# GpSimd sums the weights of two chunks over the keys in attention 2, TensorE multiplies the sum with ones once

## Chip, cores and metric

The kernel runs on one core of a Trainium2 chip. The metric is the device time of one execution in microseconds (us); lower is better. Engine names in the profile: PE is TensorE, PEld its weight loads, DVE is VectorE, ACT is ScalarE, POOL is GpSimd, SP is SyncE, which issues every transfer.

## What is computed

32 signals of 80000 samples become 626 frames of 128 coefficients each (an MDCT). Then, per batch of 626 rows:

```python
h  = mdct(x)                                  # (32, 626, 128)
a  = layernorm(h)
Q1, K1, V1 = heads(a)                         # 4 heads of 32
local = merge(softmax(top5(Q1 K1^T / sqrt(32))) V1) @ Wo1.T + bo1
Q2, K2, V2 = heads(local)
glob  = merge(softmax(Q2 K2^T / sqrt(32)) V2) @ Wo2.T + bo2
h  = h + layernorm(a + glob) * gamma + beta
n  = layernorm(h); m = (layernorm(n) * ln_g + ln_b) @ attn_w.T + attn_b + n
y  = gelu(m @ fc1[e].T + b1) @ fc2[e].T + b2  # expert e fixed by position
h  = h + gelu(y @ next_w.T + next_b)
```

## The kernel before

A batch has 626 rows, five tiles of up to 128 (`NT`). Every engine runs its own program, written out by hand and joined by semaphores. One pass of the loop is one value of `it`; it has a phase X and a phase Y, each of 20 slots (five tiles of rows by four heads). `Plan` says what each slot holds, and every engine walks the slots in the same order, so on each engine the order is fixed.

In phase X the score tiles of attention 1 of batch `it` are made (`score`, two matmuls a slot, L572 and L573), and VectorE finds the eight largest of each row (L800). In phase Y the score tiles of attention 2 of batch `it - 1` are made, and VectorE takes each row's maximum (L803). From these VectorE makes a bound per row (`limits`), TensorE turns it into a row (`rows1`, `rows2`), and SP copies it into `stack`, so that a second product with keys on the partitions (`turn`, L586) gives scores minus bound. ScalarE takes the exponent into `prob` (L713), a ring of six blocks.

A block is one tile of keys by one chunk of queries by four heads, 128 x 4 x 256 numbers (chunks 0 and 1 have 256 queries, chunk 2 has 114). There are 15 blocks per attention, five for each chunk. `values` (L606, L610) multiplies a block with the values, four matmuls, one for each head, and with ones, four more, which sum the weights over the keys. Both add up over the five blocks of a chunk in one PSUM bank, `product`. ScalarE copies it out (`copy_out`, L723), VectorE takes reciprocals (L864) and the product `attnT` (L869). For attention 1 VectorE masks each block before (L850). Attention 2 of batch `it - 2` has its exponents and values in X and the first slots of Y, attention 1 of batch `it` in Y and the first slots of the next X.

`value_slot` says in which slot a block's values stand: blocks 0 and 1 of a chunk together, blocks 2 to 4 together, each `VALUE_LAG` slots after the last exponent of the group. In attention 2 the groups of chunks 0 and 1 stood in slots 7, 11, 13 and 17, those of chunk 2 in slots 19 and 21 (slot 1 of Y).

`JOBS` gives VectorE small work in given slots: `limits1` and `limits2` (two parts each, part 1 for the last tile), and `stats_h`, `stats_hh`, `stats_h2` (L881), the statistics for layer norms. It is done after the slot's maximum. The Gelus of ScalarE stand in slot 0 of Y. `UNITS` gives TensorE the projections: q and k of attention 2 in slots 7, 8, 11, 12 of X (`q2`, `k2`), the turning of `x1` in slots 3 and 4 of Y, of `nrm` in slots 4 and 5 of X, the expert's `up` in X and `down` in Y. `q` and `k` are split by ScalarE and VectorE into two halves `hi` and `lo` (L894) and sent to `stack` by SP in `send_stack`, 12 transfers for q and 12 for k (L486); q waits for the third of the four parts in the order q0, k0, q1, k1, that is for slot 11 of X.

GpSimd does the layer norms in the order of `body`: `biased` (adds a bias to `z`), `front` (norm of batch `it + 1`, giving `x1` and `hx`, which SP stores to `spill`), `final` (L1021), `residual` and `post` (giving `nrm`). `ring` has three PSUM banks, used by `turn` and all projections in turn.

## Time and profile before

| | |
|---|---|
| median of 3 runs (lowest to highest) | 2966.74 us (2966.38 to 2972.26) |
| profiled execution, its span | 2967.65 us, 2965.6 us |
| PE busy | 2663.4 us (90%), 26322 matmuls |
| DVE busy | 2158.2 us (73%) |
| ACT busy | 1717.4 us (58%) |
| POOL busy | 1192.2 us (40%) |
| mean granted clock of TensorE | 0.934 |

Busy time is the union of an engine's instructions. The page's shares are of the whole span, the windows below split them by phase. A pipelined matmul's own duration is longer than the distance from one to the next; the distance is what it costs. An idle time in brackets names what ended it.

### The profile page before, as it was taken

Reading aid. Unit: us, or ns where it says so; the run is one execution under the profiler, and the core shown is the slowest. Engines: PE = TensorE matmul, PEld = TensorE weight load, DVE = VectorE, ACT = ScalarE, POOL = GpSimd, SP = SyncE. Lnnn points to the kernel's source line nnn. Section 1 sums busy time; section 2 is a strip of 40 time slices with the busy share of each in tenths; the row PEclk is TensorE's granted clock in tenths of the full one; section 3 lists DMA queues with packets and bytes.
Section 4 is the critical chain, followed back from the end, with each engine's and each line's share of the span. In section 5 each row is a group of like instructions: output and inputs, shape, how many; then the busy total and the mean of one; then the engine's idle time right before and its main releaser. Section 6 shows DMA issues by size and latency. Waiting matters only on the chain.

```text
span 2965.6 us, 69575 instructions
## 1 busy us (share of the span) xinstructions
PE 2663.4 (90%) x26322; PEld 1994.2 (67%) x26322; DVE 2158.2 (73%) x3794; ACT 1717.4 (58%) x3390; POOL 1192.2 (40%) x2059
## 2 busy tenths in 40 slices
PE   4788999999999999999999999998999999999875
PEld 3466766677776677677667667676777766776653
DVE  2678777777877777787777788777778777777630
ACT  1344666665566666556666565666556666655543
POOL 3114333344533344553334454333445433443323
PEclk6789999999999999999999999999999999999987
DMA  2222333233233323223332323332332333222120
GB/s 70 66 69 75 80 80 86 75 79 83 75 85 80 83 73 82 79 73 85 88 79 75 82 75 80 84 88 70 83 79 73 85 80 85 73 75 66 41 53 30
DMA packets 123451, 224.03 MB, mean 76 GB/s; under 512 B 31120, under 2 KB 51152, under 8 KB 123088
## 3 DMA queue, kind: packets, MB, share of 16 engines
q1 hardware_dynamic: 123120, 219.58, 28.3%
q8 instruction: 212, 3.47, 0.5%
q14 instruction: 119, 0.97, 0.1%
HBM read 49.22 MB, written 31.23 MB: 27 GB/s over the span
## 4 chain that ended last, share of the span: by engine, by line
PE 63%; DVE 11%; POOL 9%; ACT 7%; issue 7%; SPq 2%; DMA 1%; POOLq 0%; DVEq 0%; ACTq 0%
PE ring L586 12%; PE product L606 9%; PE product L610 8%; PE scores L572 5%; PE ring L673 5%; PE ring L648 5%; PE scores L573 4%; PE ring L677 4%; DVE prob L850 3%; DVE most L803 3%; PE ring L656 2%; PE ring L626 2%; SPq L486 2%; DVE stage L864 2%; POOL xf L961 2%
## 5 line engine op out<-in xcount | busy, mean ns | idle before, releaser
L713 ACT ACTIVATE prob<-ring 128x512 f32<-128x512 f32 (+3 forms) x1600 | 891.1, 591 | 351.4 <-PE ring L586 278.3
L800 DVE MAX8 top<-scores 128x8 f32<-128x626 f32 (+1 forms) x640 | 510.7, 807 | 453.1 <-PE scores L573 452.6
L803 DVE TENSOR_REDUCE most<-scores 128x1 f32<-128x626 f32 (+1 forms) x640 | 499.9, 795 | 110.4 <-PE scores L573 109.0
L850 DVE SCALAR_TENSOR_TENSOR prob<-prob 128x1024 f32<-128x1024 f32 (+3 forms) x480 | 537.0, 1125 | 6.6 <-ACT prob L713 6.5
L606 PE MATMUL product<-prob,val 128*32 128x256 f32 (+1 forms) x7680 | 529.3, 347 | 2.0 <-DVE prob L850 1.8
L610 PE MATMUL product<-prob,ones 128*32 128x256 f32 (+1 forms) x7680 | 518.5, 342 | 0.0
L1021 POOL TENSOR_TENSOR gz<-gz,h_old 128x640 f32<-128x640 f32 x32 | 49.3, 1539 | 863.6 <-ACT gz L747 863.6
L606 PEld LDWEIGHTS product<-prob,val 128*32 128x32 f32 (+1 forms) x7680 | 206.0, 110 | 167.7 <-ACT prob L713 45.5
L610 PEld LDWEIGHTS product<-prob,ones 128*32 128x32 f32 (+1 forms) x7680 | 241.0, 111 | 112.1 <-issue 2.8
L864 DVE RECIPROCAL stage<-stage 128x128 f32<-128x128 f32 (+1 forms) x320 | 278.3, 902 | 36.8 <-ACT stage L723 36.8
L723 ACT COPY stage<-product 128x512 f32<-128x512 f32 (+1 forms) x192 | 96.9, 504 | 274.8 <-PE product L610 274.8
L938 POOL TENSOR_TENSOR part<-stat 128x5 f32<-128x5 f32 x96 | 76.9, 801 | 420.4 <-DVE stat L881 420.0
L586 PE MATMUL ring<-stack1a 104*128 104x256 f32 (+3 forms) x960 | 216.6, 334 | 29.6 <-ACT prob L713 16.2
L586 PE MATMUL ring<-stack1b 104*128 104x256 f32 (+3 forms) x960 | 213.1, 330 | 23.0 <-ACT prob L713 15.1
L894 DVE TENSOR_TENSOR lo<-full,hi 128x242 fp32r<-128x242 f32 (+1 forms) x256 | 145.9, 570 | 108.0 <-ACT full L736 95.8
L586 PEld LDWEIGHTS ring<-stack1a 104*128 104x128 f32 (+1 forms) x960 | 151.3, 204 | 94.8 <-issue 32.6
L586 PEld LDWEIGHTS ring<-stack1b 104*128 104x128 f32 (+1 forms) x960 | 148.9, 201 | 85.5 <-issue 32.0
L586 PE MATMUL ring<-stack2b 104*128 104x256 f32 (+3 forms) x960 | 191.5, 317 | 1.2 <-DMA stack2b<-limit_row 1.2
L586 PE MATMUL ring<-stack2a 104*128 104x256 f32 (+3 forms) x960 | 189.4, 314 | 0.5 <-ACT full L736 0.4
L673 PE MATMUL ring<-xaT,expert 128*128 128x242 f32 (+1 forms) x512 | 184.2, 443 | 1.8 <-ACT prob L713 0.3
L985 POOL TENSOR_TENSOR hh<-xf,hxp 128x640 f32<-128x640 f32 x32 | 51.7, 1615 | 331.3 <-ACT xf L425 331.3
L586 PEld LDWEIGHTS ring<-stack2b 104*128 104x128 f32 (+1 forms) x960 | 138.9, 190 | 49.6 <-issue 35.6
(141 smaller groups left out, 5359.0 us busy)
## 6 DMA issues: line engine op xcount, KB each, us to landing
spill<-hx SPq DMA_DIRECT2D x32, 640.0 KB, 2.9
hxp<-spill SPq DMA_DIRECT2D x32, 640.0 KB, 4.0
stack1a<-hi SPq DMA_DIRECT2D x256, 78.2 KB, 2.1
stack1b<-hi SPq DMA_DIRECT2D x256, 78.2 KB, 2.1
stack2a<-hi SPq DMA_DIRECT2D x256, 78.2 KB, 2.1
stack2b<-hi SPq DMA_DIRECT2D x256, 78.2 KB, 2.1
expert<-experts SPq DMA_DIRECT2D x32, 514.5 KB, 3.5
h_old<-h SPq DMA_DIRECT2D x32, 320.0 KB, 2.7
```

The lines of the kernel that those rows point to most:

```text
L572: pe.matmul(scores[0:m, k % 2, S0:S1], q, kk[:, 0:N0], start=True, stop=True)
L586: mm = pe.matmul(ring[0:m, at, x * n_c:(x + 1) * n_c], both[:, 1, h, j * P:j * P + m], both[:, 0, h, lo_c:lo_c + n_c], start=True, stop=True)
L606: pe.matmul(product[h * DK:(h + 1) * DK, 0, 0:n_c], val[a][0:m, j, h * DK:(h + 1) * DK], weights[:, h, :], start=(j == 0), stop=False)
L610: mm = pe.matmul(product[h * DK:(h + 1) * DK, 1, 0:n_c], ones[0:m, :], weights[:, h, :], start=False, stop=(j == NT - 1))
L648: mm = pe.matmul(o[:, 0:n_c], w, src[:, lo_c:lo_c + n_c], start=True, stop=True)
L673: mm = pe.matmul(o[:, 0:n_c], expert[:, k * P:(k + 1) * P], xaT[:, lo_c:lo_c + n_c], start=True, stop=True)
L713: act.activation(prob[0:m, plan.place_in(phase, b, BLOCKS, RING), heads[0]:heads[-1] + 1, 0:n_c], ring[0:m, n % BANKS, 0:len(heads) * n_c] ...
L800: dve.max(top[0:m, k, :], src).then_inc(scores_free, 1)
L803: dve.tensor_reduce(most[0:m, k:k + 1], src, AX.X, ALU.max, negate=True).then_inc(scores_free, 1)
L850: dve.scalar_tensor_tensor(here, here, KEPT, here, ALU.is_ge, ALU.mult).then_inc(masked, 1)
L864: dve.reciprocal(here[:, 1, at:at + size], here[:, 1, at:at + size]).then_inc(inverse_found, 1)
L894: dve.tensor_tensor(lo[:, w, lo_c:lo_c + n_c], full[:, (n - 1) % 2, 0:n_c], hi[:, w, lo_c:lo_c + n_c].bitcast(F32), ALU.subtract).then_inc ...
```

## The change

For chunks 0 and 1 of attention 2 the ones matmuls of each block go. GpSimd adds the five blocks of a chunk element by element into `total`, four additions of 128 x 1024, and TensorE multiplies `total` with ones once per chunk, after the last block's values. `total` is one buffer, so the second chunk's first addition waits until the first chunk's sum was used (`summed`). `block_done` is now told by the values alone; the exponent that overwrites a block waits for its addition (`added`) as well. `add_up` stands in GpSimd's order between `biased` and `front`. The values of attention 2 stand one slot later: 8, 12, 14, 18, and 0 and 2 of Y. SP stores `spill` after the q and k of attention 2 and the first limits. Some of VectorE's jobs change slots: `limits1` part 1 from 19 of X to 4 of Y, `limits2` part 1 from 19 of Y to 1 of X, `stats_hh` from 11 to 9 and `stats_h2` from 17 to 16 of Y; `rows2` part 1 goes from 2 to 3 of X. `xaT` and `yT` share the buffer of `nrmT`, which makes room for `total`.

```diff
@@ -79,7 +79,7 @@
         X: {
             0: [("mdct", 1, 0)],
             1: [("mdct", 1, 1)],
-            2: [("rows2", -2, 1)],
+            3: [("rows2", -2, 1)],
             4: [("turn_n", -3, 0)],
             5: [("turn_n", -3, 1)],
             6: [("mix", -3, 0)],
@@ -123,23 +123,23 @@
     GROUP_END = (1, 1, 4, 4, 4)
 
     MASK_LAG = 1
-    VALUE_LAG = (2, 3)
+    VALUE_LAG = (3, 3)
 
     OUT_LAG = 1
     INVERSE_LAG = (3, 3, 4)
 
     JOBS = {
         X: {
+            1: [("limits2", -2, 1)],
             3: [("stats_h", 1, 0)],
             15: [("limits1", 0, 0)],
-            19: [("limits1", 0, 1)],
         },
         Y: {
             0: [("gelus", -3, 0)],
-            11: [("stats_hh", -2, 0)],
+            4: [("limits1", 0, 1)],
+            9: [("stats_hh", -2, 0)],
             15: [("limits2", -1, 0)],
-            17: [("stats_h2", -2, 0)],
-            19: [("limits2", -1, 1)],
+            16: [("stats_h2", -2, 0)],
         },
     }
 
@@ -221,6 +221,19 @@
                     if self.place_in(q, m, per, ring) == self.place_in(phase, n, per, ring):
                         return per * self.t_before(j, q) + m + 1
         return 0
+    def last_user(self, it, back, phase, b):
+        if b >= RING:
+            return phase, it.index - back, b - RING
+        j, q = it.index - back, phase
+        while j >= -1:
+            j, q = (j, 0) if q == 1 else (j - 1, 1)
+            if j >= -1 and self.t_exists(j, q):
+                for m in range(BLOCKS - 1, -1, -1):
+                    if self.place_in(q, m, BLOCKS, RING) == self.place_in(phase, b, BLOCKS, RING):
+                        return q, j, m
+        return None
 
     def slot_units(self, it, phase, slot):
         return [u for u in self.UNITS[phase].get(slot, []) if self.has(it, u[1])]
@@ -291,6 +304,8 @@
         top = sb("top", [P, TILES, 8])
         most = sb("most", [P, TILES])
         prob = sb("prob", [P, RING, H, 256])
+        total = sb("total", [P, H, 256])
         stage = sb("stage", [P, 2, 2, 256])
         attnT = [sb(f"attnT{a}", [P, C]) for a in (1, 2)]
         hh = sb("hh", [P, NT, D])
@@ -299,10 +314,10 @@
         xf = sb("xf", [P, NT, D])
         nrm = sb("nrm", [P, NT, D])
         nrmT = sb("nrmT", [P, CP])
-        xaT = sb("xaT", [P, C])
+        xaT = yT = nrmT
         expert = sb("expert", [P, experts.shape[2]])
         gT = sb("gT", [P, KH, C])
-        yT = sb("yT", [P, C])
         z = sb("z", [P, NT, D])
         gz = sb("gz", [P, NT, D])
         stat = sb("stat", [P, 3, NT, 6])
@@ -329,6 +344,8 @@
         scores_full, scores_free = sem("scores_full"), sem("scores_free")
         masked = sem("masked")
         block_done = sem("block_done")
+        added = sem("added")
+        summed = sem("summed")
         product_full, product_free = sem("product_full"), sem("product_free")
         inverse_found = sem("inverse_found")
         divided = sem("divided")
@@ -380,6 +397,10 @@
 
         def chunk_number(it, phase, n, back=0):
             return it.at(lambda j: 3 * plan.t_before(j - back, phase) + n)
+        def additions(j, chunk, k):
+            return 8 * (j + plan.T_OFF[X]) + 4 * chunk + k
 
         def attended(engine, it, off, a, n):
 
@@ -507,14 +528,14 @@
                         alone(sp, h2_ready, batch(it, -3, 1, 1))
                     alone(sp, spill_out, batch(it, -2, 16, 16))
                     sp.dma_start(hxp[:].rearrange("p a c -> p (a c)"), spill[it.index - 2]).then_inc(spill_in, 16)
-                if plan.has(it, 1):
-                    alone(sp, hx_ready, batch(it, 1, 2, 2))
-                    sp.dma_start(spill[it.index + 1], hx[:].rearrange("p a c -> p (a c)")).then_inc(spill_out, 16)
                 if plan.has(it, -1):
                     send_stack(it, 1, 0, -1)
                     send_stack(it, 1, 1, -1)
                 if plan.has(it, 0):
                     send_limits(it, 0, 0, 0)
+                if plan.has(it, 1):
+                    alone(sp, hx_ready, batch(it, 1, 2, 2))
+                    sp.dma_start(spill[it.index + 1], hx[:].rearrange("p a c -> p (a c)")).then_inc(spill_out, 16)
                 if plan.has(it, -4):
                     alone(sp, out_ready, batch(it, -4, 1, 1))
                     full_rows = (NT - 1) * P
@@ -603,8 +624,16 @@
                 if j == 0 and (3 * plan.t_before(it.index - back, phase) + chunk >= 1):
                     pe.wait_ge(product_free, chunk_number(it, phase, chunk, back))
                 for h in range(H):
-                    pe.matmul(product[h * DK:(h + 1) * DK, 0, 0:n_c], val[a][0:m, j, h * DK:(h + 1) * DK], weights[:, h, :],
-                              start=(j == 0), stop=False)
+                    mm = pe.matmul(product[h * DK:(h + 1) * DK, 0, 0:n_c], val[a][0:m, j, h * DK:(h + 1) * DK], weights[:, h, :],
+                                   start=(j == 0), stop=False)
+                if a == 1 and chunk < 2:
+                    mm.then_inc(block_done, 1)
+                    if j == NT - 1:
+                        pe.wait_ge(added, additions(it.index - back, chunk, 4))
+                        for h in range(H):
+                            mm = pe.matmul(product[h * DK:(h + 1) * DK, 1, 0:n_c], ones[:], total[:, h, 0:n_c], start=False, stop=True)
+                        mm.then_inc(summed, 1)
+                    return
 
                 for h in range(H):
                     mm = pe.matmul(product[h * DK:(h + 1) * DK, 1, 0:n_c], ones[0:m, :], weights[:, h, :],
@@ -708,8 +737,11 @@
                 n = plan.tile_number(it, back, phase, i)
                 act.wait_ge(ring_full, n + 1)
                 before = plan.user_before(it, back, phase, b, BLOCKS, RING)
-                if heads[0] == 0 and (before):
+                if heads[0] == 0 and before:
                     act.wait_ge(block_done, before)
+                    q, its, m_b = plan.last_user(it, back, phase, b)
+                    if q == X and m_b < 2 * NT:
+                        act.wait_ge(added, additions(its, m_b // NT, max(m_b % NT, 1)))
                 act.activation(prob[0:m, plan.place_in(phase, b, BLOCKS, RING), heads[0]:heads[-1] + 1, 0:n_c],
                                ring[0:m, n % BANKS, 0:len(heads) * n_c].rearrange("p (h c) -> p h c", c=n_c),
                                ACT.Exp).then_inc(ring_free, 1)
@@ -717,6 +749,8 @@
             def copy_out(it, back, phase, chunk):
                 n_c = CHUNK[chunk][1]
                 act.wait_ge(block_done, block_number(it, phase, NT * (chunk + 1), back))
+                if phase == X and chunk < 2:
+                    act.wait_ge(summed, 2 * (it.index - back + plan.T_OFF[X]) + chunk + 1)
                 before = plan.user_before(it, back, phase, chunk, 3, 2)
                 if before:
                     act.wait_ge(divided, before)
@@ -1009,6 +1043,24 @@
                 alone(pool, step, batch(it, off, STEPS[2], NORM + 4 + NT))
                 scaled(nrm, xf, rstd_x, 0.0, nrm_ready)
 
+            def add_up(it, chunk):
+                j = it.index + plan.T_OFF[X]
+                n_c = CHUNK[chunk][1]
+                def block_of(b, m):
+                    return prob[0:m, plan.place_in(X, NT * chunk + b, BLOCKS, RING), :, 0:n_c]
+                if 2 * j + chunk >= 1:
+                    alone(pool, summed, 2 * j + chunk)
+                for k in range(1, NT):
+                    m = rows(k)
+                    exponents(pool, it, 0, X, plan.last_turned(NT * chunk + k))
+                    pool.sem_inc(passed, 1)
+                    if k > 1:
+                        pool.wait_ge(added, additions(it.index, chunk, k - 1))
+                    first = block_of(0, m) if k == 1 else total[0:m, :, 0:n_c]
+                    pool.tensor_tensor(total[0:m, :, 0:n_c], first, block_of(k, m), ALU.add).then_inc(added, 1)
             def biased(it, off):
                 done(pool, it, off, "next", 1)
                 if it.index + off >= 1:
@@ -1023,6 +1075,9 @@
             def body(it):
                 if plan.has(it, -4):
                     biased(it, -4)
+                if plan.has(it, -2):
+                    add_up(it, 0)
+                    add_up(it, 1)
                 if plan.has(it, 1):
                     front(it, 1)
                 if plan.has(it, -4):
```

## Rows read from the trace of the kernel before

**Rows 1.** Windows of X, Y: length; busy PE, PEld, DVE, ACT, POOL (count); clock; DMA.
```profile
1397.80:1444.50 46.70, 46.08 (x507) 34.52 (x507) 30.24 (x61) 27.84 (x58) 19.91 (x38) 0.96 0.30 79
1444.50:1483.50 39.00, 34.34 (x317) 25.51 (x317) 36.29 (x59) 25.73 (x49) 16.98 (x26) 1.00 0.33 83
```

**Rows 2.** Timeline of SP: start us, us, engine line, tiles, count, [idle before <-releaser].
```profile
1426.19 5.79 SPq L486 DMA_DIRECT2D stack2b<-hi  x8
...
1439.62 3.28 SPq L486 DMA_DIRECT2D stack2b<-hi  x4
...
1525.60 2.49 SPq L486 DMA_DIRECT2D stack2a<-hi  x4
```

**Rows 3.** The sender's line: time from issue to landing.
```profile
DMA to landing us min/median/max: 2.0/2.1/3.9
```

**Rows 4.** Timeline of TensorE: first scores of two phases Y.
```profile
1444.45 0.38 PE L572 MATMUL scores<-stack2b 96*128 96x314 f32 x1
...
1530.57 0.41 PE L572 MATMUL scores<-stack2a 96*128 96x314 f32 x1
```

**Rows 5.** Timeline of VectorE: `lo` of q's second half.
```profile
1425.69 0.41 DVE L894 TENSOR_TENSOR lo<-full,hi 128x242 fp32r<-128x242 f32 x1 [0.71 <-ACT full L736]
```

**Rows 6.** Timeline of TensorE: its waits in Y and at X's first score.
```profile
1448.58 0.41 PE L572 MATMUL scores<-stack2b 96*128 96x314 f32 x1 [1.05 <-DVE most L803]
...
1450.43 0.50 PE L586 MATMUL ring<-stack1a 104*128 104x256 f32 x2 [0.85 <-ACT prob L713]
...
1464.65 0.41 PE L572 MATMUL scores<-stack2b 96*128 96x314 f32 x1 [0.25 <-DVE most L803]
...
1483.48 0.60 PE L572 MATMUL scores<-stack1b 96*128 96x314 f32 x1 [1.80 <-DVE most L803]
```

**Rows 7.** Timeline of ScalarE: table load ahead of attention 1's exponents.
```profile
1448.48 1.28 ACT L713 ACT_TABLE_LOAD   x1
```

**Rows 8.** Timeline of VectorE around Y and one unhindered `attnT` product.
```profile
1396.53 0.42 DVE L869 TENSOR_TENSOR attnT<-stage 128x256 f32<-128x256 f32 x1
...
1444.09 0.17 DVE L825 TENSOR_TENSOR step_of<-top 128x4 f32<-128x4 f32 x1
...
1445.31 0.16 DVE L843 TENSOR_TENSOR limit<-step_of,limit 128x4 fp32r<-128x4 f32 x1
...
1448.44 1.69 DVE L869 TENSOR_TENSOR attnT<-stage 128x256 f32<-128x256 f32 x1
1450.06 2.25 DVE L803 TENSOR_REDUCE most<-scores 128x1 f32<-128x626 f32 x3
...
1463.80 0.80 DVE L803 TENSOR_REDUCE most<-scores 128x1 f32<-128x626 f32 x1
1464.52 1.05 DVE L881 BATCH_NORM_STATS2 stat<-hh 128x6 f32<-128x128 f32 x5
```

**Rows 9.** TensorE's waits from 500 to 2700 us: us in total, times, longest.
```profile
PE ring L635 <- POOL nrm L961: 14.8, 16, 2.7
```

**Rows 10.** Timeline of TensorE: a block's matmuls in X.
```profile
1425.43 0.61 PE L606 MATMUL product<-prob,val 128*32 128x256 f32 x8
1425.86 0.61 PE L610 MATMUL product<-prob,ones 128*32 128x256 f32 x8
```

**Rows 11.** Timeline of GpSimd: `front` and the final addition.
```profile
1410.56 0.50 POOL L938 TENSOR_TENSOR part<-stat 128x5 f32<-128x5 f32 x1
...
1415.28 2.49 POOL L961 TENSOR_SCALAR x<-hraw,rstd,shift 128x128 f32<-128x128 f32 x5 [0.31 <-POOL shift L956]
...
1448.31 1.54 POOL L1021 TENSOR_TENSOR gz<-gz,h_old 128x640 f32<-128x640 f32 x1 [27.53 <-ACT gz L747]
```

**Rows 12.** Line L993: duration ns min/median/max.
```profile
L993 POOL TENSOR_TENSOR h<-xf,hxp x32: 1530/2340/2347, 264.6 to 2921.1; 128x640 f32<-128x640 f32 x32
```

**Rows 13.** Windows of the next phase Y: whole, and a slow stretch in it.
```profile
1530.60:1570.60 40.00, 35.44 (x320) 26.76 (x317) 37.29 (x61) 26.03 (x49) 17.25 (x26) 0.96 0.32 80
...
1537.90:1541.30 3.40, 3.40 (x13) 2.72 (x12) 3.40 (x6) 2.14 (x6) 0.00 (x0) 0.51 0.36 125
```

## Prediction

> **What bounds the kernel now.** I read the windows of single phases first, as the shares of the page average two unlike stages. One pass of the loop is a phase X (20 slots, scores of attention 1, values of attention 2) and a phase Y (20 slots, scores of attention 2, values of attention 1). In X, TensorE is busy 46.1 of 46.7 us and VectorE 30.2: X is TensorE's. In Y, VectorE is busy 36.3 of 39.0 us and TensorE 34.3 [rows 1]: Y is VectorE's, with TensorE close behind. The pass of these rows takes 85.7 us.
>
> Next the boundary from X to Y. Y's first score needs all 24 transfers of q and k of attention 2, which SP issues one by one: from 1426.19 to 1442.90 in this pass [rows 2], and a transfer lands 2.1 us after its issue begins [rows 3], some 1.5 us after it ends: at about 1444.4. The first score of Y starts at 1444.45 [rows 4]. The sender starts when VectorE has written `lo` of the second half of q (1425.69 + 0.41) [rows 5]. So from that job, slot 11 of X, to Y's first score there is a path of 18.3 us (1444.4 - 1426.1) over SP that no matmul shortens. In the pass shown it ends together with TensorE's work. In the next one the last issue ends at 1528.09, lands near 1529.6, and the score starts at 1530.57: 1.0 us of margin. These two are the ends of what the 25 passes between 500 and 2700 us show; the mean margin there, worked out in the same way, is 0.45 us.
>
> Then Y itself. TensorE waits 1.05 us for VectorE in slot 3, then 0.85 us in slot 4 for the first exponents, 0.25 us for VectorE in slot 13, and 1.80 us for VectorE at the first score of X [rows 6]. The exponents come late because ScalarE does the two Gelus first, then copies chunk 2 out, then loads its table again (from 1448.48, 1.28 us) [rows 7]. VectorE works without a gap from 1450.06, where the maxima of slots 2 to 4 begin, to the maximum of slot 11 at 1463.80 [rows 8]. The last wait of a pass is TensorE's for `nrm`, 14.8 us over the same 25 passes, 0.6 per pass [rows 9].
>
> **The change, part by part.**
>
> *Ones matmuls.* The four matmuls of a block start 0.43 us after the four before them (1425.43 to 1425.86) [rows 10], one set for the values, one for ones. Per chunk of attention 2 five sets become one, in two chunks: 8 x 0.43 = 3.47 us less per pass, all in X, where TensorE is the bound. Taken alone that is 32 x 3.47 = 111 us. But only the first of the four value groups (blocks 0 and 1, now in slot 8) stands ahead of q's second half in slot 11: 2 x 0.43 = 0.87 us arrive at `lo`. The other 2.6 us lie beside SP's 18.3 us. So Y's first score comes earlier by 0.87 us plus the margin of 0.45, less the 0.1 that is left between landing and start even in the tight pass: 0.87 + 0.35 = **1.2 us**. What SP had in front of the sender (the store of `spill`, which waits for `hx`) moves behind `send_limits`; had it stayed, the sender would wait for GpSimd's later front. Moved, it waits itself, and what is queued behind it (the output's store) waits for the same engine later anyway.
>
> *GpSimd's additions.* No row shows 128x1024. The 128x640 addition takes 1.54 us undisturbed [rows 11] and 2.34 in the median of L993 [rows 12]; by length 2.5 to 3.7 us each, and I take 2.5, the undisturbed one, as VectorE in X has few operations with two SBUF inputs. Four in a chunk are 10 us (15 at the upper end), each after the one before. The second chunk's first waits until the first sum has been multiplied, in slot 12, near 1426.5 if TensorE's slots of before are shifted by the sets taken out or moved from ahead of them; the last then ends near 1437 (1441.5). TensorE asks for it in slot 18, in the same way near 1438. It could wait 2 us there without cost, as the transfers hold Y's first score until 1443.2. Cost 0, upper end 1.5 us. ScalarE's exponents wait for additions too, but for ones two slots or more back. GpSimd's front comes behind both chunks now: from its first row to the end of `x1` 7.2 us (1410.56 to 1417.77) [rows 11], so near 1444, and TensorE turns `x1` in slot 3 of Y near 1448: hidden by 4 us; with the upper price, 0.5 to 1 us late.
>
> *The lock.* VectorE's product for `attnT` took 1.69 us at 1448.44, where GpSimd's addition ran from 1448.31 to 1449.85, and 0.42 at 1396.53 [rows 8, 11]: it stood until GpSimd was done. The Trainium skill (SBUF — State Buffer, on engine port contention) says that a VectorE instruction with two SBUF inputs and a GpSimd instruction that reads SBUF hold a shared pair of ports in turn, the second blocked for the whole of the first. This trace agrees, by the 1.27 us of that pair; the rule speaks against the change, since by it each of VectorE's six two-input jobs in X (four `lo`, two `attnT`) could stand for a whole addition, and if 1 us a pass of that reached TensorE the sum would be 32 us higher. By the rows: six jobs by half an addition are 7.5 us of VectorE, which idles 16 us in X [rows 1], and the sender's `lo`, near 1424.8, falls between the first chunk's last addition (near 1422) and the second's first (1426.5). I put it at 0, upper end 1 us.
>
> *From Y's first score to slot 4.* TensorE now has both value groups of chunk 2 here (0.8 and 1.2 us). ScalarE's copy of chunk 2 waits for the second, so its table load and exponents follow Y's first score and not the Gelus, 5.4 us after it where it was 6.0 (1450.43 - 1444.45) [rows 4, 6]: the 1.05 us for VectorE goes, since the ten small operations of the limits and the reciprocals no longer precede its first two maxima. Gain **0.5 us**.
>
> *VectorE's jobs.* The second limits of attention 1 (1444.09 to 1445.47, 1.35 us) [rows 8] move from the end of X, where ScalarE's Gelus cover them, to slot 4 of Y, ahead of the gapless stretch. The statistics of `hh` (1.05 us) move from behind the maximum of slot 11 to slot 9, in front of it. Between the maxima of slots 4 and 11 VectorE had 12.3 us (1452.31 to 1464.60); it gets 14.7. TensorE's slot 13, which waits for the maximum of slot 11 already, comes later by 2.4 less about 0.15 by which TensorE's own work was the later one before: **+2.25 us**. If the order of waits hides it, 0. From there to X's first score VectorE has the statistics of `hh` no longer, and the 1.80 us wait takes up a part: of 1.05 us I count 0.5, **-0.5 us** (0 to -1.0).
>
> *The statistics of `h2`, the limits of attention 2, `rows2`.* One slot earlier with `hh`'s two slots makes `nrm` some 3 us earlier: the **0.6 us** wait goes. The limits' second half and `rows2` have 13 slots until they are used. The three buffers in one add no wait: their users follow one another on TensorE and ScalarE.
>
> *The sum* per pass: -1.2 - 0.5 + 2.25 - 0.5 - 0.6 = -0.55 us, over 32 batches 18 us. The profiled execution took 2967.65 us (span 2965.6, launch and end 2 us); that gives 2950. The median of the three runs is 0.9 us below it: **2949 us**.
>
> **Rivals.**
> *VectorE's moved jobs are hidden* (0 in place of 2.25): TensorE's slot 4 then comes late for another reason, and the limits run while VectorE would idle. Then 2.8 us a pass, 90 us: 2877. For it: the additions may hold VectorE and TensorE up at that place anyway. Against it: no gap on VectorE there [rows 8].
> *The whole of TensorE's saving is kept*, with `nrm`'s: 4.1 x 32 = 130 us, 2837. Against it: the path over SP [rows 2 to 5].
> *Slower, by the granted clock.* After the waits of slots 2 to 4 the clock stood at 0.51 for 3.4 us in one pass (1537.90) [rows 13], the half level, 1.2 GHz; that Y lasted 40.0 us, the one of rows 1 at full clock 39.0. The change gives TensorE 3.5 us less work and new idle places, at Y's first score and in slots 7 to 13. If the clock falls in each pass after slot 13, where down-projection and values are TensorE's alone, 3.4 us at half level cost 1.7 us; less the 0.55 that is +1.15, 37 us: 3004 with all passes, 2976 with half of them. It decides from 0.55 us, a third of such a stretch, per pass.
> *The additions come late* (3.7 us each, lock included): `x1` and the sum each hold TensorE by 1 to 1.5 us beyond cover, with +1.5 net: 3000.
> That the ones matmuls cost nothing, being overlapped, is excluded by the spacing of 0.43 us.
>
> **How the numbers follow.** Forecast 0.42; moved jobs hidden 0.20; whole saving 0.04; clock 0.24; late additions 0.10. The forecast's own range, with the terms' ends (-1.05 to +0.2 us a pass), is 2933 to 2973; of its 0.42 I give 0.10 to within 0.2% (6 us) of the time before, about what can be told from no change here. Faster: 0.32 + 0.20 + 0.04 = 0.56; same 0.10 and 0.02 of the clock; slower 0.22 + 0.10 = 0.32. The range goes from the hidden jobs to the middle of the clock's cases and just short of the late additions, 2872 to 2995, and leaves out 0.2.
>
> **What would show it.** Right: X's first score to Y's shorter by only 1 to 1.5 us with TensorE idle 1.5 to 2.5 us before Y's first score on DMA `stack2`; in slots 8 to 13 of Y more waits of TensorE for VectorE's maxima; no wait for `nrm`; additions of 2.4 to 2.7 us. Wrong: X shorter by 3 us or more; maxima of Y with gaps; long waits of TensorE for `total`; a mean granted clock far from 0.934.

## The result, and the profile after

The changed kernel takes **3118.5 us** (median of four runs, 3116.8 to 3119.3) against 2966.6 beside it: 1.0513 times as long, interval 1.0495 to 1.0530. It is 152 us slower, and the forecast of 2949 and the range up to 2995 both miss. The profiled execution has a span of 3117.1 us, at a mean granted clock of 0.894 (before 0.934).

Lines have moved: in the new file the scores are L593 and L594, the values L627, the one multiplication of the sum with ones L634, MAX8 L834, the small operations of the limits L859 to L877, `attnT` L903, `lo` L928, GpSimd's additions L1062.

From first score to first score, averaged over 23 passes in the middle, X grew from 47.2 to 49.5 us and Y from 39.8 to 42.7: 5.1 us a pass, and 30 such passes are the 152 us (the passes at the two ends are only partly filled). Differences of times are divided by these 30 below. The windows of one pass of after (columns as in [rows 1]: length, busy time and count of PE, PEld, DVE, ACT and POOL, granted clock, share and rate of the DMAs) are X, Y, the idle stretch in X, the one behind it, and the stretch of Y behind slot 13:

```profile
1385.30:1434.80 49.50, 43.41 (x411) 32.55 (x411) 34.87 (x55) 26.48 (x56) 35.58 (x39) 0.90 0.25 62
1434.80:1477.40 42.60, 37.90 (x350) 28.47 (x349) 35.72 (x64) 26.96 (x51) 18.53 (x33) 0.92 0.33 91
1423.80:1428.50 4.70, 0.12 (x2) 0.05 (x1) 4.56 (x11) 0.18 (x1) 3.87 (x11) 0.78 0.56 131
1428.30:1434.80 6.50, 6.35 (x49) 3.82 (x49) 1.96 (x4) 2.23 (x5) 5.67 (x10) 0.62 0.28 62
1457.40:1461.00 3.60, 3.60 (x10) 2.69 (x11) 3.60 (x5) 0.60 (x1) 2.86 (x6) 0.56 0.45 108
```

X was TensorE's [rows 1]; now TensorE is busy 2.7 us less in it (43.41 for 46.08) and X lasts 2.8 us longer. It stands still for 4.7 us (third row), in which VectorE is busy all the time, and then works through 6.5 us at 0.62, that is mostly at 1.2 GHz (fourth row). The view of waits, from 500 to 2800 us, says for whom TensorE waits, and it is the same place in each of the 25 passes:

```profile
PE scores L593 <- DVE top L834: 114.9, 26, 4.9
PE ring L607 <- ACT prob L745: 62.6, 50, 2.2
PE scores L593 <- DVE most L837: 45.3, 51, 1.1
PE ring L677 <- DVE attnT L903: 34.1, 24, 1.5
```

There is no wait for GpSimd's `total`, and none for `nrm` [rows 9]. So the engine that got the new work is never what TensorE waits for. The timeline of VectorE shows why it was late with the maximum. These are the limits of slot 15 of X:

```profile
1420.27 0.82 DVE L834 MAX8 top<-scores 128x8 f32<-128x626 f32 x1 [1.81 <-PE scores L594]
1421.12 1.44 DVE L859 TENSOR_TENSOR step_of<-top 128x16 f32<-128x16 f32 x1
1422.48 0.16 DVE L860 TENSOR_SCALAR step_of<-top 128x16 f32<-128x16 f32 x1
1422.57 0.17 DVE L861 TENSOR_TENSOR step_of<-top 128x16 f32<-128x16 f32 x1
1422.66 2.33 DVE L862 TENSOR_SCALAR step_of<-top 128x16 f32<-128x16 f32 x1
1424.92 0.16 DVE L864 SCALAR_TENSOR_TENSOR step_of<-step_of 128x16 f32<-128x16 f32 x1
...
1425.96 1.76 DVE L898 RECIPROCAL stage<-stage 128x128 f32<-128x128 f32 x2
1427.64 0.76 DVE L834 MAX8 top<-scores 114x8 f32<-114x626 f32 x1
```

GpSimd at the same time (the second row is three additions, so they end near 1420.1, 1422.5 and 1424.96):

```profile
1415.27 2.37 POOL L1062 TENSOR_TENSOR total<-prob 128x1024 f32<-128x1024 f32 x1 [4.73 <-PE product L634]
1417.71 7.25 POOL L1062 TENSOR_TENSOR total<-total,prob 128x1024 f32<-128x1024 f32 x3
1424.92 0.22 POOL L972 TENSOR_TENSOR part<-stat 128x5 f32<-128x5 f32 x1
```

An operation on 16 columns, 0.16 us long elsewhere, stands until the running addition is done (1421.12 + 1.44 = 1422.56), two more slip through as the next addition begins, and the fourth stands for all of that one (to 1424.99). Each addition waits for the one before it, which leaves some 0.08 us between two of them; in that gap the held operation gets its turn. The ten operations take 4.9 us where the ten of the other part took 1.4 [rows 8]. Behind them in VectorE's order lie two reciprocals and then the maximum of slot 16, for which the scores of slot 18 wait, since the two score buffers alternate. On TensorE:

```profile
1423.14 0.73 PE L607 MATMUL ring<-stack2b 104*128 104x114 f32 x4
1428.45 0.61 PE L593 MATMUL scores<-stack1b 96*114 96x314 f32 x1 [4.58 <-DVE top L834]
...
1442.02 0.51 PE L607 MATMUL ring<-stack1b 104*128 104x256 f32 x2 [2.24 <-ACT prob L745]
```

The last row belongs to slot 4 of Y and is taken up below. The fifth window row shows the clock at 0.56 behind slot 13 of Y. Between 500 and 2800 us a stretch at half level begins there in all 25 phases Y, and in none of the 26 of the kernel before. Its half-level stretches inside Y begin 5 to 8 us behind the first score, in 19 of the 26; [rows 13] shows one of them.

### The profile page after: what moved, and what is told of

The parts are those of the page before. It is cut to its first block, busy times and chain, and to the rows that moved or that the text cites. A ratio compares the mean times of both kernels' runs of the same rounds, so it can differ in the third digit from the quotient of the medians.

```text
span 3117.1 us, 66054 instructions
## 1 busy us (share of the span) xinstructions
PE 2655.5 (85%) x24274; PEld 1978.3 (63%) x24274; DVE 2257.0 (72%) x3794; ACT 1709.3 (55%) x3390; POOL 1731.1 (56%) x2315
## 4 chain that ended last, share of the span: by engine, by line
PE 57%; DVE 25%; ACT 8%; issue 6%; POOL 2%; SPq 1%; DMA 1%; POOLq 0%; DVEq 0%; ACTq 0%
PE product L627 11%; PE ring L607 9%; PE scores L593 5%; PE ring L677 5%; PE ring L706 5%; DVE stage L898 4%; PE scores L594 4%; PE product L639 4%; PE ring L655 4%; DVE most L837 4%; DVE top L834 3%; PE ring L702 3%; DVE prob L884 3%; DVE stat L915 3%; DVE attnT L903 3%
## 5 line engine op out<-in xcount | busy, mean ns | idle before, releaser
L834 DVE MAX8 top<-scores 128x8 f32<-128x626 f32 (+1 forms) x640 | 513.0, 807 | 421.6 <-PE scores L594 419.8
L627 PE MATMUL product<-prob,val 128*32 128x256 f32 (+1 forms) x7680 | 532.1, 371 | 0.8 <-DVE prob L884 0.5
L884 DVE SCALAR_TENSOR_TENSOR prob<-prob 128x1024 f32<-128x1024 f32 (+3 forms) x480 | 504.2, 1057 | 5.4 <-ACT prob L745 5.4
L1062 POOL TENSOR_TENSOR total<-total,prob 128x1024 f32<-128x1024 f32 (+1 forms) x192 | 458.7, 2389 | 78.8 <-ACT prob L745 66.2
L1062 POOL TENSOR_TENSOR total<-prob 128x1024 f32<-128x1024 f32 x64 | 151.9, 2374 | 354.7 <-ACT prob L745 207.0
L627 PEld LDWEIGHTS product<-prob,val 128*32 128x32 f32 (+1 forms) x7680 | 215.0, 115 | 201.2 <-issue 84.8
L639 PE MATMUL product<-prob,ones 128*32 128x114 f32 (+3 forms) x5120 | 321.8, 323 | 0.0
L593 PE MATMUL scores<-stack1a 96*128 96x314 f32 (+1 forms) x320 | 113.7, 355 | 109.8 <-DVE top L834 77.2
L639 PEld LDWEIGHTS product<-prob,ones 128*32 128x32 f32 (+1 forms) x5120 | 157.5, 111 | 57.3 <-issue 3.3
L702 PE MATMUL ring<-nrmT,expert 128*128 128x242 f32 (+1 forms) x512 | 192.9, 462 | 0.0
L593 PE MATMUL scores<-stack1b 96*128 96x314 f32 (+1 forms) x320 | 112.4, 351 | 92.3 <-DVE top L834 77.2
```

The lines of the kernel that those rows point to most:

```text
L593: pe.matmul(scores[0:m, k % 2, S0:S1], q, kk[:, 0:N0], start=True, stop=True)
L627: mm = pe.matmul(product[h * DK:(h + 1) * DK, 0, 0:n_c], val[a][0:m, j, h * DK:(h + 1) * DK], weights[:, h, :], start=(j == 0), stop=False)
L639: mm = pe.matmul(product[h * DK:(h + 1) * DK, 1, 0:n_c], ones[0:m, :], weights[:, h, :], start=False, stop=(j == NT - 1))
L702: mm = pe.matmul(o[:, 0:n_c], expert[:, k * P:(k + 1) * P], xaT[:, lo_c:lo_c + n_c], start=True, stop=True)
L834: dve.max(top[0:m, k, :], src).then_inc(scores_free, 1)
L884: dve.scalar_tensor_tensor(here, here, KEPT, here, ALU.is_ge, ALU.mult).then_inc(masked, 1)
```

## The experiments

Times are medians; a ratio stands against the kernel before, run on the same chip (2968 to 2970 us). Lengths of X and Y are means over the passes in the middle of the traced execution, and waits are TensorE's between 500 and 2800 us. "..." in a diff marks lines left out. "Limits late" and "old slots" are used as names below.

**VectorE's jobs alone (e1).** The kernel before, with the jobs in the change's slots.

```diff
-            2: [("rows2", -2, 1)],
+            3: [("rows2", -2, 1)],
...
+            1: [("limits2", -2, 1)],
-            19: [("limits1", 0, 1)],
...
-            11: [("stats_hh", -2, 0)],
-            17: [("stats_h2", -2, 0)],
-            19: [("limits2", -1, 1)],
+            4: [("limits1", 0, 1)],
+            9: [("stats_hh", -2, 0)],
+            16: [("stats_h2", -2, 0)],
```

> The kernel before with only the slots of VectorE's jobs and of rows2 as in the changed kernel: no additions on GpSimd, ones matmuls as before. Theory J (the moved jobs cost, as the prediction counted): +2.25 us in slots 4 to 13 of Y, less 0.5 and 0.6 us, about +1.1 us a pass, 3003 us. Theory L (the loss comes from GpSimd's additions, which hold VectorE's small operations of the limits in slot 15 of X): within 0.5% of 2966 us.

2995.9 us, ratio 1.0093 (1.0059 to 1.0127): +27 us, 0.9 us a pass. In the traced execution, which took 3012.6 us and so more than the median, Y grows from 39.8 to 42.0 and X shrinks from 47.2 to 46.6. So the moved jobs are a loss by themselves, but a sixth of what has to be explained.

**Additions of two columns (e2).** The change, whose additions keep all their waits but take next to no time.

```diff
...
-                    pool.tensor_tensor(total[0:m, :, 0:n_c], first, block_of(k, m), ALU.add).then_inc(added, 1)
+                    pool.tensor_tensor(total[0:m, :, 0:2], first, block_of(k, m)[:, :, 0:2], ALU.add).then_inc(added, 1)
...
```

> The changed kernel with each addition done on 2 of the 256 columns (the rest of the sum is left at ones, so the sums over the keys are not those of the reference): every wait and the order stay, each addition takes 0.2 to 0.3 us in place of 2.4. Theory L: the limits of slot 15 take 1.4 us again, TensorE's wait of 4.6 us in slot 18 falls under 1 us, near the predicted 2949 us (2930 to 2985). Theory O (the order alone, with limits and reciprocals of slot 15 ahead of the maximum that slot 18 waits for): 3050 to 3120 us.

2958.8 us, 0.9945 (0.9917 to 0.9972). With additions at next to no price the time is near the forecast (2949), and their price is 160 us. It isn't the order of the work alone, the second theory, for that is kept here; the ten operations of the limits take 1.6 us in this trace (1.5 before, 4.9 in the change). By what way the price reaches TensorE, the next runs take apart.

**Limits late (e3).** The first limits of attention 1 in slot 17 of X in place of 15, behind the additions, and the rows made of them in slot 19 in place of 18.

```diff
-            18: [("rows1", 0, 0), ("up", -3, 6)],
-            19: [("up", -3, 7)],
+            18: [("up", -3, 6)],
+            19: [("rows1", 0, 0), ("up", -3, 7)],
...
-            15: [("limits1", 0, 0)],
+            17: [("limits1", 0, 0)],
```

> The changed kernel with the first limits of attention 1 in slot 17 in place of 15 of X and rows1 part 0 in slot 19 in place of 18; additions as they are. Theory L: the limits then start when the last addition is nearly done, the maximum of slot 16 waits only for the reciprocals, and TensorE's wait in slot 18 goes: 4.6 us and part of the half-clock stretch behind it, 92.2 to about 85.5 us a pass, 2905 to 2960 us. Theory J: the wait moves to slot 19 and at most 2 us a pass are won, 3050 us or more.

3025.9 us, 1.0170 (1.0141 to 1.0199): 93 us back, 3.1 us a pass, by moving ten short operations past GpSimd's last addition. The time lies between the two expectations: the wait for the maximum of slot 16 is gone, as theory L had it, but what stands behind it comes to light in the waits of TensorE:

```profile
PE scores L593 <- DVE most L837: 68.1, 103, 1.3
PE scores L593 <- DMA stack2a<-hi: 35.9, 13, 3.3
PE scores L593 <- DMA stack2b<-hi: 35.8, 13, 3.3
PE ring L677 <- DVE attnT L903: 33.9, 24, 1.5
```

2.75 us a pass at Y's first score on the transfers of q and k: the path over SP, which in the changed kernel itself nobody sees, as TensorE is later there.

**Old slots in the changed kernel (e4).** All moved jobs and `rows2` back in their slots of before, the first limits still in slot 15.

```diff
...
-            1: [("limits2", -2, 1)],
...
+            19: [("limits1", 0, 1)],
...
-            4: [("limits1", 0, 1)],
-            9: [("stats_hh", -2, 0)],
+            11: [("stats_hh", -2, 0)],
...
```

> The changed kernel with VectorE's jobs and rows2 in their slots of before (limits of attention 1 part 1 in slot 19 of X, statistics in 11 and 17 of Y, limits of attention 2 part 1 in 19 of Y); the limits of slot 15 stay where they were in both kernels. Theory L: the wait of 4.6 us in slot 18 stays, 3080 to 3140 us. Theory J: most of the loss goes, under 3020 us.

3090.3 us, 1.0400 (1.0384 to 1.0415): 28 us back, as e1 had it, and the wait for the maximum stays (120.6 us, 26 times).

**GpSimd busy, but with short fills (e5).** Each addition is replaced by four fills of 128x768, which read nothing, and an addition of two columns of one head.

```diff
+                    for n in range(4):
...
+                        pool.memset(spare_fill[:], 1.0).then_inc(filled, 1)
+                    pool.wait_ge(filled, at + 4)
...
```

> The changed kernel with each addition replaced by four fills of 128x768 of a buffer that nobody reads, about 2.4 us of GpSimd that reads nothing from SBUF, and an addition on 2 columns for the waits (the sums over the keys are not those of the reference). Theory L, that GpSimd's additions hold VectorE because both read SBUF: the limits of slot 15 take 1.4 us, the wait of slot 18 falls under 1 us, 2930 to 2990 us as with additions on 2 columns. Rival D, that the additions are simply long, so that sums and buffers come late: 3060 to 3130 us, near the 3118 of the changed kernel.

3024.7 us, 1.0186 (1.0171 to 1.0202), between the two expectations. GpSimd is busy longer per step (3.12 + 0.22 us against 2.37), the sums come so late that TensorE now waits for `total` (19.7 us in 23 times), and still the kernel is 94 us faster than the change; so lateness is not what cost the 152 us. But the fills don't leave VectorE alone, though theory L had assumed it: the ten operations of the limits take 2.1 us (4.9 in the change, 1.5 in the kernel before), and the wait for the maximum is 44.6 us in 26 times (114.9 in the change). The limits in the trace:

```profile
1466.12 0.19 DVE L861 TENSOR_TENSOR step_of<-top 128x16 f32<-128x16 f32 x1
1466.23 0.64 DVE L862 TENSOR_SCALAR step_of<-top 128x16 f32<-128x16 f32 x1
1466.31 0.56 DVE L863 TENSOR_TENSOR step_of<-top 128x16 f32<-128x16 f32 x1
1466.41 0.47 DVE L864 TENSOR_SCALAR step_of<-top 128x16 f32<-128x16 f32 x1
...
1467.63 0.34 DVE L877 CAST limit<-step_of 128x16 fp32r<-128x16 f32 x1
```

and GpSimd's rows there (four fills of 0.78 us in a row):

```profile
1463.72 3.12 POOL L1067 MEMSET spare_fill<- 128x768 f32 x4
1466.92 0.22 POOL L1069 TENSOR_TENSOR total<-total,prob 128x2 f32<-128x2 f32 x1
```

The one-input TENSOR_SCALAR stands until the running fill ends (1466.84); L863 and L864, begun behind it, end with it. The two-input operation L861 went through inside a fill. What is short here is the hold: to the end of one fill and not of one addition. Like the additions, the fills wait for one another.

Where GpSimd's instructions follow one another without a wait, the same trace shows a longer hold: in Y, by the two additions of `hx` and the one of `gz`.

```profile
1481.21 4.19 DVE L905 TENSOR_TENSOR attnT<-stage 128x256 f32<-128x256 f32 x1
```
```profile
1480.57 1.54 POOL L1014 TENSOR_TENSOR hx<-hraw,row 128x640 f32<-128x640 f32 x1
1482.07 1.54 POOL L1016 TENSOR_TENSOR hx<-x,row 128x640 f32<-128x640 f32 x1
1483.56 1.55 POOL L1080 TENSOR_TENSOR gz<-gz,h_old 128x640 f32<-128x640 f32 x1
```

The second and the third begin before the one ahead has ended, and the product (0.40 us elsewhere) stands through all three, to 1485.40. It lasts 3.6 to 4.8 us here in 25 passes, and in the pass shown TensorE then waits 1.26 us for VectorE's next maximum.

**Limits late and old slots together (e6).** The edits of e3 and e4 in one kernel.

```diff
...
-            15: [("limits1", 0, 0)],
+            17: [("limits1", 0, 0)],
+            19: [("limits1", 0, 1)],
...
-            4: [("limits1", 0, 1)],
-            9: [("stats_hh", -2, 0)],
+            11: [("stats_hh", -2, 0)],
...
```

> The changed kernel with the first limits of attention 1 in slot 17 and rows1 part 0 in slot 19, as before, and all other jobs of VectorE and rows2 in their slots of before. If the cost of the lock in slot 15 and the cost of the jobs moved in Y add up: 3026 less 28 us, 2985 to 3010 us. If the saving of TensorE showed in full behind them: under 2900 us.

3013.6 us, 1.0147 (1.0129 to 1.0164): 12 us less than e3, where 28 had come in e4, and just above the range for costs that add up. In the traces Y is 2.0 us shorter than in e3 (43.9 to 41.9) and X 1.3 longer (45.2 to 46.5); TensorE waits for `nrm` again (19.4 us in 10 times), and Y's first score still waits for the transfers (2.7 us a pass). Why the two don't add was not taken apart further.

**The same with q's second half one slot earlier (e7).** It opens the path over SP.

```diff
-            10: [("up", -3, 0), ("v1", 0, 0)],
-            11: [("q2", -1, 1)],
+            10: [("q2", -1, 1)],
+            11: [("up", -3, 0), ("v1", 0, 0)],
```

> As the kernel with late first limits and old jobs, but q of attention 2, second half, in slot 10 and the first up-projection and values of attention 1 in slot 11 of X. Theory S, that the 24 transfers behind this q hold the first score of Y (2.75 us a pass of waiting on them with late limits): 1.5 to 2.5 us a pass less than that kernel, 50 to 80 us. If they don't: within 15 us of it.

2963.8 us, 0.9990 (0.9975 to 1.0005): 50 us, and the wait for the transfers at Y's first score falls from 2.7 to 0.2 us a pass. What has grown in its place are TensorE's waits for `attnT`, from 27.1 us in 19 times to 79.2 in 51. Two of VectorE's rows, what waits for them, and GpSimd's:

```profile
1412.99 2.16 DVE L903 TENSOR_TENSOR attnT<-stage 128x256 f32<-128x256 f32 x1
1420.47 1.70 DVE L903 TENSOR_TENSOR attnT<-stage 128x114 f32<-128x114 f32 x1
```
```profile
1415.30 0.89 PE L677 MATMUL ring<-attnT,wf 128*128 128x384 f32 x2 [1.42 <-DVE attnT L903]
1422.32 0.65 PE L677 MATMUL ring<-attnT,wf 128*128 128x242 f32 x2 [1.63 <-DVE attnT L903]
```
```profile
1412.51 4.85 POOL L1062 TENSOR_TENSOR total<-total,prob 128x1024 f32<-128x1024 f32 x2
1419.60 2.44 POOL L1062 TENSOR_TENSOR total<-total,prob 114x1024 f32<-114x1024 f32 x1 [2.23 <-ACT prob L745]
```

Both products begin behind an addition that has just begun, by 0.5 and 0.9 us, and stand.

**e6 with additions of two columns (e8).** Is the path over SP the next bound even if GpSimd costs nothing?

```diff
...
-                    pool.tensor_tensor(total[0:m, :, 0:n_c], first, block_of(k, m), ALU.add).then_inc(added, 1)
+                    pool.tensor_tensor(total[0:m, :, 0:2], first, block_of(k, m)[:, :, 0:2], ALU.add).then_inc(added, 1)
...
```

> As the kernel with late first limits and old jobs, with additions on 2 of 256 columns (sums over the keys not those of the reference): what the change would give with additions for nothing. Theory S: the transfers keep the first score of Y, 2890 to 2940 us. Without that bound: 2835 to 2860 us, the 111 us of the matmuls taken out and more.

2935.4 us, 0.9886 (0.9857 to 0.9915). Yes: X is shorter than before by 2.3 us only, and Y's first score still waits, 80.8 us in 26 times. The view names no releaser for this wait; the score starts 0.09 us behind the last landing of q and k in every pass between 500 and 2700 us. Y is 1.4 us longer than before: the second limits of attention 1 are held there too (one operation of 128x4 per pass, up to 2.69 us), which e10 and e12 take up.

**GpSimd lets `attnT` go first (e9).** e7, in which the second and the fourth addition of the first chunk wait for VectorE's `attnT` of attention 1.

```diff
+                    if chunk == 0 and k in (2, 4) and plan.has(it, -1):
+                        attended(pool, it, -1, 0, 2 if k == 2 else 3)
+                        pool.sem_inc(passed, 1)
```

> The kernel with the late limits, the old slots of VectorE's jobs and q's second half one slot earlier (2963.8 us), with one thing more: in the first chunk's additions GpSimd starts the second one only when VectorE has made attention 1's `attnT` of chunk 1, and the fourth one only when that of chunk 2 is made. Every operation is kept. Lock theory: the two products of 2.16 and 1.70 us, which TensorE waits for (3.06 us a pass), take 0.3 to 0.5 us again, TensorE's waits for `attnT` fall from 3 us a pass to under 1, and the time falls by 1 to 3 us a pass: 2870 to 2930 us. Rival, that these products are only late and not held (or that the wait is covered by the transfers of q and k anyway): additions that start later can only cost, 2960 to 2990 us.

**2920.6 us, 0.9838 (0.9824 to 0.9851)**: 43 us less than e7, by two added waits. TensorE's waits for `attnT` fall to 25.5 us in 26 times. The products are short, and the additions start behind them:

```profile
1401.80 0.40 DVE L903 TENSOR_TENSOR attnT<-stage 128x256 f32<-128x256 f32 x1
1408.57 0.25 DVE L903 TENSOR_TENSOR attnT<-stage 128x114 f32<-128x114 f32 x1
```
```profile
1402.38 5.12 POOL L1065 TENSOR_TENSOR total<-total,prob 128x1024 f32<-128x1024 f32 x2 [1.13 <-DVE attnT L903]
1409.00 2.37 POOL L1065 TENSOR_TENSOR total<-total,prob 114x1024 f32<-114x1024 f32 x1 [1.50 <-DVE attnT L903]
```

This is the whole computation, and it beats the kernel before by 48 us and the changed one by 198.

**e7 with additions of two columns (e10).**

```diff
...
-                    pool.tensor_tensor(total[0:m, :, 0:n_c], first, block_of(k, m), ALU.add).then_inc(added, 1)
+                    pool.tensor_tensor(total[0:m, :, 0:2], first, block_of(k, m)[:, :, 0:2], ALU.add).then_inc(added, 1)
...
```

> The same kernel (late limits, old slots of the jobs, q's second half early; 2963.8 us) with additions that are two columns wide, so that the sums and the output are not the reference's: the additions cost next to nothing, TensorE's ones matmuls are left out as in the change. It measures what the change would be worth without GpSimd's price and without the path over SP. Theory of the path: both covers are away, so more of the 3.47 us a pass arrives than in the narrow kernel with the old order (2935.4 us): 2850 to 2900 us. Rival, that another bound stands right behind (VectorE in Y, the clock): 2915 to 2940 us.

2912.3 us, 0.9806 (0.9793 to 0.9820): the expectation of 2850 to 2900 missed, and the rival's range (from 2915) seemed nearly right. X is down to 42.7 us, but Y has grown to 42.7. In Y's first slots VectorE has a row like those of the change:

```profile
1420.03 2.35 DVE L859 TENSOR_TENSOR step_of<-top 128x4 f32<-128x4 f32 x1
```
```profile
1419.31 1.54 POOL L1012 TENSOR_TENSOR hx<-hraw,row 128x640 f32<-128x640 f32 x1
1420.81 1.54 POOL L1014 TENSOR_TENSOR hx<-x,row 128x640 f32<-128x640 f32 x1
```
```profile
1424.37 0.63 PE L593 MATMUL scores<-stack2b 96*128 96x314 f32 x1 [2.29 <-DVE most L837]
```

With cheap additions GpSimd's front comes earlier, and its `hx` additions now meet the second limits: an operation on four columns stands through the rest of the first and all of the second (to 1422.36), as these follow each other without a wait.

**The order alone (e11).** The kernel before with q's second half early, as a control.

```diff
-            10: [("up", -3, 0), ("v1", 0, 0)],
-            11: [("q2", -1, 1)],
+            10: [("q2", -1, 1)],
+            11: [("up", -3, 0), ("v1", 0, 0)],
```

> The kernel before with q's second half in slot 10 and the up-projection and values' unit in slot 11, nothing else. Control for the runs that have this order: theory of the prediction, the path over SP ends together with TensorE's work in the kernel before (mean margin 0.45 us a pass), so there is little to gain, 2950 to 2970 us. If the order alone gives 1.5 us a pass (2920 us or less), the gain in the changed kernel was no sign of a path that its saving had laid open.

2986.8 us, 1.0062 (1.0049 to 1.0076): a loss of 18 us, not the expected nothing. X grows by 0.8 us. Most of it is a new wait of TensorE at the projection that now comes earlier, 24.5 us and more into X, for `attnT` and what makes it (L648: 15.1 us in 25 times, 0.6 a pass; none before); the rest stays open. The 50 us of e7 are then no general merit of this order: they come where the transfers are what Y waits for.

**e10, with GpSimd's `hx` behind the limits (e12).**

```diff
+                if plan.has(it, 0):
+                    alone(pool, limit_step[0], batch(it, 0, 2 * ROW_STEPS[0], 2 * ROW_STEPS[0]))
                 pool.tensor_tensor(hx_t[:, 0], hraw[:], wide(beta_row), ALU.add).then_inc(hx_ready, 1)
```

> The kernel with two-column additions and q's second half early (2912.3 us; sums and output not the reference's), with one thing more: GpSimd starts its first `hx` addition only when VectorE has written the second limits of attention 1. In that kernel the first of those limits' operations, 128x4, lasted 2.28 us in the mean, to the end of GpSimd's `hx` addition, just behind Y's first scores. Lock theory: the operation takes 0.16 us again, TensorE's waits for the maxima of Y fall by 1 to 2 us a pass, and the time falls to 2850 to 2890 us, the range in which the narrow kernel had been expected. Rival, that the next bound is Y's own VectorE work and the granted clock: the operation is short again, but the time stays at 2900 to 2920 us.

2822.1 us, 0.9494 (0.9476 to 0.9512): 90 us for one wait on GpSimd, more than the theory gave it. The operation is short, and `hx` follows the limits:

```profile
1385.00 0.17 DVE L859 TENSOR_TENSOR step_of<-top 128x4 f32<-128x4 f32 x1
```
```profile
1386.57 1.55 POOL L1014 TENSOR_TENSOR hx<-hraw,row 128x640 f32<-128x640 f32 x1 [2.25 <-DVE limit L877]
```

X takes 42.4 us and Y 39.7, the Y of before; the mean granted clock is 0.945 (e10: 0.926). The rival "Y's own VectorE work" falls: what lengthened Y was one more hold, at the place where VectorE has no slack. The clock that it names follows the wait: from 4 to 9 us behind Y's first score it is 0.64 in the mean of e10's phases Y (0.50 right behind the wait shown) and 1.00 in e12's.

**Read as one chain**, each kernel with one thing more than the one before it: change 3118.5; limits late 3025.9; old slots 3013.6; q early 2963.8; `attnT` first 2920.6. Additions at next to no price in the same order, with `hx` behind the limits, took 2822.1, and the 98 us between are about the price that the real additions still have. Some of it is seen: in e9 the 128x384 `lo` lasts 736 ns in the mean and `attnT` of 128x256 1160 ns, in e12 525 and 565. The rest wasn't taken apart.

## Why the prediction was wrong, step by step

**The step that failed: "I put it at 0, upper end 1 us" (the lock).** It was priced from VectorE's *six two-input jobs*, `lo` and `attnT`, and from VectorE's idle 16 us in X. Both are wrong in kind. The list left out the ten small operations of the limits in slot 15, although their place was known and the additions' times were forecast well: the second chunk from 28.7 to 39.2 us behind X's first score (measured 30.0 to 39.7), and the limits stand at 35.8 (1421.12). And the idle 16 us are spread over X, while a hold falls where it falls: here ahead of two reciprocals and the one maximum that the next scores wait for. Put at 0, the term measured 3.1 us a pass for the limits (e3, with what the clock adds) and 1.4 for `attnT` (e7 to e9, in another order); all that the additions cost is 5.3 us a pass (e2).

The Trainium skill (SBUF — State Buffer, "Who interferes with whom") names more than the two-input instruction as a taker of the pair of ports that VectorE shares with GpSimd: a one-input `tensor_scalar` or a cast can take it too, when its operands allow a mode that uses both ports, and then it collides with any GpSimd instruction, while the two-input one collides with those that read SBUF. The traces agree: TENSOR_TENSOR 1.44 us and TENSOR_SCALAR 2.33 us behind additions; behind fills TENSOR_SCALAR 0.64 us and CAST 0.34, and a TENSOR_TENSOR inside a fill at 0.19. RECIPROCAL, one input, is not held: in the changed kernel 63 of 128x128 that began beside a running addition took 914 ns in the mean, the others 919. The prediction used half of that rule.

**Additions, 2.5 us each:** 2.37 to 2.41 measured; TensorE never waits for the sum or for `x1`. Right, with cost 0 on that path in the changed kernel. The rival "additions come late" had the right sign, but lateness was not the mechanism.

**The path over SP:** right. It is hidden in the changed kernel by a greater delay; e3 shows 2.75 us a pass of it, e7 opens it for 50 us, and e8 shows that it holds the saving back with free additions too. Its size was off: X gained 2.3 us there, not 1.2.

**From Y's first score to slot 4, -0.5 us:** wrong in sign. The matmul that the prediction moved from 6.0 to 5.4 us behind Y's first score comes 7.3 behind it, in the mean; TensorE waits there 2.24 us for an exponent in the pass shown (1442.02). The exponents still follow the Gelus on ScalarE, and not only the copy of chunk 2: the table load ahead of the Gelus starts 0.86 us behind Y's first score, where it started 0.42 us ahead of it before.

**VectorE's jobs, net +1.15 us a pass with the tail and `nrm`:** e1 measured +0.9, e4 +0.9. The size of the sum is right, its single terms weren't measured apart, and the rival that hides them fell. **The wait for `nrm`** is gone, as forecast.

**The rival of the clock** named its place rightly: behind slot 13 of Y the clock is at the half level in each pass. The 0.51 that it read in one pass, behind slots 2 to 4, stood in 19 of 26 phases Y of the kernel before. Where a run takes a long wait of TensorE away, the clock rises: with that of slot 18 gone (e3) the mean goes from 0.894 to 0.919. So it is read here as a follower and not as the cause, but what it adds to the 152 us was not measured apart. The larger such stretch, behind the 4.58 us wait in X, was not on the list.

**The whole saving**, 4.1 us a pass, was dismissed at 2837 us. (In it 8 x 0.43 is 3.44 and not 3.47, which changes nothing.) e12 gets 4.9 (147 us over 30 passes), but with additions at next to no price, and after three things that the change doesn't do: holds out of VectorE's way, q early, the jobs in their old slots.

That e2 (2958.8) comes near the forecast is no proof of its other terms either: X's was too small, and that of Y's slot 4 had the wrong sign.

## What to carry to other kernels

Before work is given to GpSimd, list every VectorE instruction that lies in the same stretch, the shortest too, and ask of each what follows it in VectorE's order; a hold lasts to the end of the GpSimd instruction that runs, and of those that follow it without a wait (4.19 us behind three in e5); it is not a share of VectorE's own time, and idle time elsewhere doesn't pay for it. Where one can't be moved, let GpSimd wait for it: in these runs two such waits gave 43 us and one, beside additions at next to no price, gave 90. When an engine gets faster or slower, its later work shifts too and meets other neighbours, so look again after each cure.

## What the runs showed of the hardware that was not expected

An operation of 0.16 us stood for 2.33 us, in every pass of the changed kernel between 500 and 2800 us. A hold does not end with the GpSimd instruction that caused it when the next one follows without a wait: two in a row held an operation for 2.35 us (e10), three for 3.6 to 4.8 us in 25 passes of e5, while additions that wait for one another let it in between them. One hold of 2.1 us a pass, taken away (e10 to e12), gave 3.0 us a pass (90 us over 30 passes): behind the wait that it made, TensorE ran at its half level (0.50 in the pass of e10 shown; e12 has 1.00 in the mean at that place), so here an idle engine was paid for twice. And pure fills on GpSimd, which read nothing, hold VectorE's TENSOR_SCALAR as well.
